# A graph layer's kernel: destinations of the edges spread by PE, a full last edge step, and a node bias added by VectorE

### Which function is being tuned?

```python
x = x + GNN(relu(layernorm(x)), edge_index, edge_attr)     # x: 50000 x 128, 12500 edges, f32
# GNN(x):
xn   = layernorm(x, g1, b1)
msg  = relu(xn[src] + edge_attr)
aggr = segment_sum(msg, dst, 50000)                        # dst is sorted
h    = (1 + eps_gin) * xn + aggr
h    = relu(h @ Wg1 + bg1) @ Wg2 + bg2
x    = x + h
f    = gelu(layernorm(x, g2, b2) @ Wf1 + bf1) @ Wf2 + bf2  # 128 -> 512 -> 128
return x + f
```

### Which lines change?

Edges: the broadcast load of the destinations in every step goes. Instead PE multiplies a column of dst_f, broadcast along the free axis, with the identity, four times a step, into a bank of PSUM, one step ahead of its use, and ScalarE's copy to dst_row reads that bank. The gathers and scatters of the last step address all 128 partitions; the index tile of that step is set to 0 ahead of the index loads, and the spare rows of the scatters go to dummy rows of the table. The weights and the first x are loaded after the table's fill has landed.

Nodes: the matmul that put the bias bg2 into ps_g goes, and VectorE adds the bias, laid out as 128x512, to h one period ahead of the addition that reads h. In VectorE's period the statistics of x2 (raw3) move ahead of the aggregation of raw2 and the variance that GpSimd's first power waits for.

```diff
--- before.py
+++ after.py
@@ -95,13 +95,8 @@
         g2_col = sb("g2_col", [P, 1])
         b2_col = sb("b2_col", [P, 1])
         bg1_col = sb("bg1_col", [P, 1])
-        ones_f32 = sb("ones_f32", [P, P])
-        ones = sb("ones", [P, P], f32r)
         bg2_rows = sb("bg2_rows", [P, P])
-        bg2_hi = sb("bg2_hi", [P, P], f32r)
-        bg2_lo = sb("bg2_lo", [P, P])
-        bg2_row1 = sb("bg2_row1", [P, P])
-        bg2_parts = sb("bg2_parts", [P, ROWS], f32r)
+        bg2_tiles = sb("bg2_tiles", [P, ROWS])
         bf2_col = sb("bf2_col", [P, 1])
         bf1_col = sb("bf1_col", [P, HC])
         bf1_all = sb("bf1_all", [P, HC])
@@ -123,7 +118,6 @@
         src_i = sb("src_i", [P, STEPS, TILES], i32)
         dst_i = sb("dst_i", [P, STEPS, TILES], i32)
         dst_f = sb("dst_f", [P, STEPS, TILES])
-        dst_row_i = [sb(f"dst_row_i{k}", [P, ROWS], i32) for k in range(ER)]
         attr = [sb(f"attr{k}", [P, TILES, P]) for k in range(ER)]
         us = sb("us", [P, TILES, P])
         ws = sb("ws", [P, TILES, P])
...
+        ps_dst = ps_h[0:2]
...
@@ -257,8 +252,6 @@
         def load_edges(eng, s):
             k, parts = s % ER, parts_of(s)
             first = s * ROWS
-            eng.dma_start(dst_row_i[k][0:parts, 0:parts * TILES],
-                          dst[first:first + parts * TILES].rearrange("(o n) -> o n", o=1).to_broadcast([parts, parts * TILES])).then_inc(edge_in[k], 16)
             eng.dma_start(attr[k][0:parts, :, :], edge_attr[first:first + parts * TILES, :].rearrange("(p j) f -> p j f", j=TILES)).then_inc(edge_in[k], 16)
 
         block = ctx.enter_context(nc.Block())
@@ -285,6 +278,7 @@
 
             def load_indices():
                 whole = (STEPS - 1) * ROWS
+                sp.wait_ge(last_set, 1)
                 for vector, there in ((src, src_i), (dst, dst_i)):
                     sp.dma_start(there[:, 0:STEPS - 1, :], vector[0:whole].rearrange("(s p j) -> p s j", p=P, j=TILES)).then_inc(index_in, 16)
                     sp.dma_start(there[0:LAST_P, STEPS - 1, :], vector[whole:EDGES].rearrange("(p j) -> p j", j=TILES)).then_inc(index_in, 16)
@@ -305,6 +299,8 @@
                 load_edges(sp, s)
             for part in range(FILL_PARTS):
                 fill_table(part)
+            for r in range(FR):
+                sp.wait_ge(table_filled[r], 16 * len(range(r, FILL_PARTS, FR)))
             load_weights()
 
             def load_x(g):
@@ -343,10 +339,10 @@
 
         @block.gpsimd
         def _(pool):
+            nc.gpsimd.memset(src_i[:, STEPS - 1, :], 0).then_inc(last_set, 1)
             nc.gpsimd.memset(ident[:, :], 0.0)
             nc.gpsimd.memset(before[:, :], 1.0)
             nc.gpsimd.memset(ones_f[:, :], 1.0)
-            nc.gpsimd.memset(ones_f32[:, :], 1.0)
             nc.gpsimd.memset(neg_half[:, :], -0.5)
             nc.gpsimd.iota(dummy_row[:, :], [[1, TILES]], base=NODES, channel_multiplier=TILES,
                            allow_small_or_imprecise_dtypes=True).then_inc(consts_set, 1)
@@ -358,18 +354,18 @@
 
 
             def gather_x(s, j):
-                k, parts = s % GR, parts_of(s)
+                k = s % GR
                 if s == 0 and j == 0:
                     pool.wait_ge(index_in, 16 * 4)
                 if s >= GR and j == 0:
                     pool.wait_ge(es_raw, s - GR + 1)
                     pool.wait_ge(es_u, s - GR + 1)
                 nc.gpsimd.nop(nofuse=True)
-                nc.gpsimd.indirect_dma_start(xs[k][0:parts, j, :], None, x,
-                                             bass.IndirectOffsetOnAxis(src_i[0:parts, s, j:j + 1], 0)).then_inc(gathered[k], 16)
+                nc.gpsimd.indirect_dma_start(xs[k][:, j, :], None, x,
+                                             bass.IndirectOffsetOnAxis(src_i[:, s, j:j + 1], 0)).then_inc(gathered[k], 16)
 
             def scatter_sums(s):
-                k, parts = s % SR, parts_of(s)
+                k = s % SR
                 pool.wait_ge(es_where, s + 1)
                 pool.wait_ge(es_out, s + 1)
                 if s == 0:
@@ -379,8 +375,8 @@
                     pool.wait_ge(scattered, 16 * TILES * s)
                 nc.gpsimd.nop(nofuse=True)
                 for j in range(TILES):
-                    nc.gpsimd.indirect_dma_start(table, bass.IndirectOffsetOnAxis(where_i[k][0:parts, j:j + 1], 0),
-                                                 sums[k][0:parts, j, :], None, compute_op=ALU.add).then_inc(scattered, 16)
+                    nc.gpsimd.indirect_dma_start(table, bass.IndirectOffsetOnAxis(where_i[k][:, j:j + 1], 0),
+                                                 sums[k][:, j, :], None, compute_op=ALU.add).then_inc(scattered, 16)
 
             for q in range(LEAD * TILES):
                 gather_x(q // TILES, q % TILES)
@@ -442,13 +438,12 @@
                 if message is not None:
 
                     s, parts = message, parts_of(message)
-                    act.wait_ge(edge_in[s % ER], 32 * (s // ER + 1))
+                    act.wait_ge(es_spread, s + 1)
                     if s >= 1:
                         act.wait_ge(es_same, s)
-                    nc.scalar.activation(dst_row[0:parts, :, 0:parts],
-                                         dst_row_i[s % ER][0:parts, 0:parts * TILES].rearrange("p (q j) -> p j q", j=TILES), ACT.Copy).then_inc(es_row, 1)
+                    nc.scalar.activation(dst_row[0:parts, :, 0:parts], ps_dst[s % 2][0:parts, :].rearrange("p (j q) -> p j q", j=TILES)[:, :, 0:parts],
+                                         ACT.Copy).then_inc(es_row, 1)
                     if s + ER < STEPS:
-                        act.wait_ge(es_row, s + 1)
                         act.wait_ge(es_attr, s + 1)
                         load_edges(nc.scalar, s + ER)
                 if stat is not None:
@@ -656,6 +651,9 @@
                     dve.wait_ge(es_move, s + 1)
                     if s >= SR:
                         dve.wait_ge(scattered, 16 * TILES * (s - SR + 1))
+                    if s == STEPS - 1:
+                        nc.vector.tensor_copy(where_i[s % SR][:, :], dummy_row[:, :]).then_inc(es_rest, 1)
+                        dve.wait_ge(es_rest, 1)
                     nc.vector.tensor_tensor(where_i[s % SR][0:parts, :], move[0:parts, :], dst_f[0:parts, s, :], ALU.add).then_inc(es_where, 1)
                 if stat is not None:
 
@@ -665,7 +663,7 @@
                         last_raw = nc.vector.bn_stats(e_raw2[0:parts, j, :], us[0:parts, j, :])
                     last_raw.then_inc(es_raw2, 1)
 
-                    dve.wait_ge(edge_in[s % ER], 32 * (s // ER + 1))
+                    dve.wait_ge(edge_in[s % ER], 16 * (s // ER + 1))
                     if s >= 1:
                         dve.wait_ge(es_pre, s)
                     nc.vector.tensor_tensor(attr_b[0:parts, :, :], attr[s % ER][0:parts, :, :],
@@ -699,19 +697,13 @@
             nc.vector.tensor_tensor(wf1_lo[:, :], wf1_g[:, :], wf1_hi[:, :].bitcast(f32), ALU.subtract)
             for c in range(SPLIT):
                 nc.vector.tensor_copy(wf2_hi[:, c, :], wf2[:, c, :])
-            nc.vector.tensor_copy(ones[:, :], ones_f32[:, :])
-            nc.vector.tensor_copy(bg2_hi[:, :], bg2_rows[:, :]).then_inc(prep, 1)
+            for j in range(TILES):
+                last_tile = nc.vector.tensor_copy(bg2_tiles[:, j * P:(j + 1) * P], bg2_rows[:, :])
+            last_tile.then_inc(prep, 1)
             dve.wait_ge(prep, 4)
             for c in range(SPLIT):
-                nc.vector.tensor_tensor(wf2_lo[:, c, :], wf2[:, c, :], wf2_hi[:, c, :].bitcast(f32), ALU.subtract)
-            nc.vector.tensor_tensor(bg2_lo[:, :], bg2_rows[:, :], bg2_hi[:, :].bitcast(f32), ALU.subtract).then_inc(prep, 1)
-            dve.wait_ge(prep, 5)
-            nc.vector.tensor_scalar(bg2_row1[:, :], bg2_lo[:, :], ident[:, 1:2], None, ALU.mult).then_inc(parts_ready, 1)
-            dve.wait_ge(parts_ready, 1)
-            for j in range(TILES):
-                last_part = nc.vector.scalar_tensor_tensor(out=bg2_parts[:, j * P:(j + 1) * P], in0=bg2_hi[:, :].bitcast(f32), scalar=ident[:, 0:1],
-                                                           in1=bg2_row1[:, :], op0=ALU.mult, op1=ALU.add)
-            last_part.then_inc(parts_ready, 1)
+                last_lo = nc.vector.tensor_tensor(wf2_lo[:, c, :], wf2[:, c, :], wf2_hi[:, c, :].bitcast(f32), ALU.subtract)
+            last_lo.then_inc(prep, 1)
             dve.wait_ge(bf1_folded, 1)
             nc.vector.tensor_tensor(bf1_all[:, :], ps_y[:, 0:HC], bf1_col[:, :], ALU.add).then_inc(prep, 1)
 
@@ -730,7 +722,7 @@
 
                     g = norm2
                     dve.wait_ge(n_psg, g.done())
-                    dve.wait_ge(n_h, g.done())
+                    dve.wait_ge(n_hb, g.done())
                     if g.low >= 2:
                         dve.wait_ge(n_xn2, g.done(back=2))
                         dve.wait_ge(n_res, g.done(back=2))
@@ -748,6 +740,12 @@
                     if g.low >= 1:
```

(42 more changed lines are left out.)

### What did one profiled run look like?

One profiled execution on the slowest core, in us unless ns is written; L12 is line 12 of the kernel. 1 busy time (PEld: TensorE's weight loads), 2 busy tenths in 40 slices (PEclk: granted clock), 3 DMA queues, 4 the chain that ended last, 5 costly groups with the idle time before them and its releaser, 6 DMA issues.

```text
span 1300.9 us, 25619 instructions
## 1 busy us (share of the span) xinstructions
PE 1087.0 (84%) x5468; PEld 841.3 (65%) x5468; DVE 1024.2 (79%) x5028; ACT 914.3 (70%) x1967; POOL 1128.7 (87%) x1192
## 2 busy tenths in 40 slices
PE   0788645245029999999999999999999999999998
PEld 0677645245016777777777777777777777777775
DVE  4999954345138898898989898988888898989882
ACT  2444422111018998989898999999998989898995
POOL 5765788787658999999999999999999999999995
PEclk9977885565558999999999999999999999999999
DMA  8996544333321222222222222222222222222220
GB/s 285 412 413 173 102 87 56 40 35 28 28 45 46 94 80 89 82 87 90 80 97 73 97 73 97 73 97 74 96 81 89 84 85 90 79 97 73 97 73 34
DMA packets 85984, 130.29 MB, mean 100 GB/s; under 512 B 20318, under 2 KB 34023, under 8 KB 85944
## 3 DMA queue, kind: packets, MB, share of 16 engines
q1 hardware_dynamic: 59212, 106.36, 23.8%
q0 software_dynamic: 20864, 12.85, 6.9%
q10 hardware_dynamic: 5868, 10.64, 2.7%
HBM read 71.47 MB, written 58.30 MB: 100 GB/s over the span
## 4 chain that ended last, share of the span: by engine, by line
PE 69%; POOL 11%; DVE 10%; issue 5%; DMA 4%; ACT 1%; SPq 0%; DVEq 0%; POOLq 0%; ACTq 0%
PE ps_h L881 21%; PE ps_y L896 13%; POOL aggregate_table L382 9%; PE ps_g L940 7%; PE ps_a L927 7%; PE ps_zy L863 7%; PE ps_y L891 4%; PE ps_y L893 4%; PE ps_y L892 3%; PE ps_x L863 3%; DMA aggregate_table<-sums,where_i 3%; PE ps_g L937 2%; DVE same L623 2%; DVE pre L651 1%; DVE ws L687 1%
## 5 line engine op out<-in xcount | busy, mean ns | idle before, releaser
L498 ACT ACTIVATE hT<-ps_h,bf_all 128x512 f32<-128x512 f32 x392 | 270.0, 689 | 7.3 <-PE ps_h L881 1.1
L398 POOL TENSOR_TENSOR hT_lo<-hT,hT_hi 128x512 fp32r<-128x512 f32 x196 | 246.3, 1276 | 3.3 <-ACT hT_hi L503 3.3
L382 POOL DMA_INDIRECT aggregate_table<-sums,where_i x100 | 166.1, 1661 | 61.0 <-issue 30.3
L430 POOL TENSOR_SCALAR xn<-x,r,nb 128x128 f32<-128x128 f32 x392 | 198.2, 518 | 19.8 <-POOL nb L424 19.8
L896 PE MATMUL ps_y<-hT,wf 128*128 128x512 f32 x392 | 200.4, 593 | 1.3 <-ACT hT L498 1.3
L415 POOL TENSOR_TENSOR r<-var,neg_half 128x8 f32<-128x8 f32 x98 | 162.6, 1659 | 26.1 <-DVE var L761 24.7
L881 PE MATMUL ps_h<-xT_hi,wf_hi 128*128 128x512 f32 x392 | 172.4, 440 | 0.6 <-DVE xT_lo L750 0.6
L817 DVE SCALAR_TENSOR_TENSOR z<-w,r,tab 128x128 f32<-128x128 f32 x392 | 123.9, 374 | 45.7 <-DMA tab<-aggregate_table 45.6
L881 PE MATMUL ps_h<-xT_lo,wf_hi 128*128 128x512 f32 x392 | 155.7, 397 | 0.0
L881 PE MATMUL ps_h<-xT_hi,wf_lo 128*128 128x512 f32 x392 | 155.0, 396 | 0.0
L503 ACT ACTIVATE hT_hi<-ps_h,bf_all 128x512 fp32r<-128x512 f32 x196 | 133.9, 683 | 0.0
(11 more groups left out here) (115 smaller groups left out, 2643.7 us busy)
## 6 DMA issues: line engine op xcount, KB each, us to landing
aggregate_table<-fill_rows SPq DMA_DIRECT2D x25, 1024.0 KB, 14.0
xn<-x_dram SPq DMA_DIRECT2D x98, 256.0 KB, 2.9
tab<-aggregate_table SPq DMA_DIRECT2D x98, 256.0 KB, 2.7
out_dram<-y SPq DMA_DIRECT2D x98, 256.0 KB, 2.0
dst_row_i<-dst_dram ACTq DMA_DIRECT2D x20, 256.0 KB, 3.7
attr<-edge_attr_dram ACTq DMA_DIRECT2D x20, 256.0 KB, 4.2
aggregate_table<-sums,where_i POOLq DMA_INDIRECT x100
dst_row_i<-dst_dram SPq DMA_DIRECT2D x4, 256.0 KB, 5.7
```

The source lines that it names most:

```text
L382: nc.gpsimd.indirect_dma_start(table, bass.IndirectOffsetOnAxis(where_i[k][0:parts, j:j + 1], 0), sums[k][0:parts, j, :], None, compute_op ...
L398: nc.gpsimd.tensor_tensor(hT_lo[:, c, :], hT[:, c, :], hT_hi[:, c, :].bitcast(f32), ALU.subtract).then_inc(n_gelu_lo, 1)
L430: last_xn2 = nc.gpsimd.tensor_scalar(xn2[g.slot(2)][:, j, :], x2[g.slot(2)][:, j, :], r3[:, j:j + 1], nb3[:, j:j + 1], ALU.mult, ALU.add)
L498: nc.scalar.activation(hT[:, c, :], ps_h[c % 3][:, :], ACT.Gelu, bias=bf1_all[:, c:c + 1]).then_inc(n_gelu, 1)
```

### How long did it take before?

| | |
|---|---|
| median of 3 runs | 1302.58 us (1301.81 to 1304.97) |
| the profiled execution's own time | 1302.67 us |
| its span | 1300.9 us |
| PE busy | 1087.0 us (84%) |
| PE weight loads | 841.3 us (65%) |
| VectorE busy | 1024.2 us (79%) |
| ScalarE busy | 914.3 us (70%) |
| GpSimd busy | 1128.7 us (87%) |
| chain that ended last | PE 69%, POOL 11%, DVE 10%, issue 5%, DMA 4% |

### Did it help?

Run time stayed within half a per cent, down by 0.2%.

| | before | after |
|---|---|---|
| median | 1304.47 us (1301.81 to 1305.59, 12 runs) | 1300.92 us (1299.56 to 1304.33, 12 runs) |
| ratio after to before | | 0.998, 95% interval 0.9971 to 0.9989 |
| span of the profiled execution | 1300.9 us | 1298.8 us |
| first z of the node stage that has waited for the table (load issued on the last scatter's landing) | 377.95 us | 357.46 us |
| node stage, from there to the end | 922.95 us | 941.3 us |

So the kernel became faster by 0.2%: the edge stage gained 20.5 us in the profiled executions and the node stage gave 18.4 us back. The 9.39 us is the distance between two xT_lo instructions of VectorE, 58 groups apart: (1024.08 - 479.41) / 58.

A forecast was written before the change was run, and what follows sets the result against it. Bound by GpSimd's chain of waits in the edges and by never-idle PE in the node groups. Edges 18 us plus nodes 16 us make 34 us: 1302.6 - 34 = 1268.6, say 1269 us, range 1260 to 1284.

The forecast's parts named there:

- the edges: Edge stage, up to about 370 us: fewer loads and a full last step gain 18 us together.
- the time of a node group: Node stage: a group takes 9.04 us, GpSimd's chain, instead of 9.20; 98 x 0.16 = 16 us gained.
- The slower way named in the prediction: Node stage: addition and moved statistics lengthen the ring through VectorE and GpSimd to 9.44 us a group; 1308 us in all.
- The bias matmul: Node stage: it holds the chain for 0.23 us in each group, so removing it gains 22.5 us at most.
- The broadcast loads that went: Edge stage, before the first scatter: 15 loads of 256 KB fewer gain about 9 us, at most 11 us.
- The full last step: Edge stage, last step: scatters and the last landing about 7 us shorter, its four gathers another 2.4 us.
- The spread of the destinations by PE and the copy of it by ScalarE: Edge stage: both were claimed to be off the path, with no size given.

### Why was the prediction right on the edges and wrong on the time?

The forecast was 1269 us, range 1260 to 1284; the kernel took 1300.92 us, against 1304.47 before. "Faster" was right by 0.2%; the size was off by 32 us.

**The main cause: an addition that starts just ahead of GpSimd's power.** VectorE's new 128x512 addition of the bias has two inputs in SBUF and stands directly behind the variance that GpSimd's power waits for (the 128x8 instruction that raises variances to -0.5). In the group read at 707 us it starts 0.15 us ahead of the power, and the power takes 2.03 us in the mean instead of 1.65. GpSimd had 0.16 us to spare in a node group of 9.20 us and so sets the pace at 9.39: 98 x 0.19, about 18 us given back. Shown by two runs: with the addition moved behind VectorE's second variance, so that the power starts first, the power took 1.65 us, a group 9.08 us and the kernel 1271.3 us; with three one-input statistics instructions of the same length in the addition's place (the bias left out) the power took 1.65 us again, a group 9.04 us, and the kernel 1268.0 us. The addition's own 0.6 us of VectorE's time costs nothing: left out altogether the kernel took 1274.6 us. In the Trainium skill, SBUF — State Buffer, SBUF: two separate sides, a VectorE instruction with two SBUF inputs and a GpSimd instruction that reads SBUF compete for one shared pair of ports, and whichever starts first has the pair for the whole instruction. The traces agree that the second input decides (power 2.03 us with it, 1.65 without) and that the order of starts decides (2.03 us and 1.65 with the same addition). They differ on the length of the hold: a power that started 0.29 us ahead of the addition ran 1.65 us, and the addition, which ran wholly within it, took its usual 0.69 us, so the power did not hold it. The measurement decides here.

**The step that failed: the time of a node group.** The prediction added up the durations of the trace of before, VectorE's with 0.61 us more (said to be about 9.0 us; its own terms, 9.20 - 0.75 + 0.61, give 9.06) and GpSimd's less its one wait (9.04 us), and took 9.04. Both sums hold only if each instruction keeps its length in its new neighbourhood. The power grew by 0.38 us. VectorE's variance, caught in GpSimd's residual addition (res), grew too, from 0.16 to 0.52 us, but that cost no time: it took 0.47 us in the kernel of 1271.3 us as well. 16 us of gain were forecast for this term, and it lost 18.4 us. The sum was good as a floor: with the collision out of the way the groups took 9.04 and 9.08 us. That the kernel of 1271.3 us comes so near the forecast is in part luck: its node stage gained some 11 us and not 16, its edge stage 20 and not 18.

**The slower way named in the prediction** had the right two engines, VectorE and GpSimd, and 9.44 us for a group against 9.39 measured, but for a wrong reason: it let the power wait longer for VectorE's moved statistics. The power waits less than before (no wait for the variance is left, where it was 0.16 us a group). With the statistics back in their old place, behind the variance, and the addition directly behind them, a group took 9.44 us and the kernel 1304.6 us: the variance then came into GpSimd's residual addition and took 1.04 us, and GpSimd's second power waited 0.31 us for what follows it. With the statistics back and the addition behind the second variance a group took 9.63 us and the kernel 1320.3 us: the addition then caught the second power (1.31 us instead of 1.01), and the two GpSimd operations behind it (nb and the four xn) were longer by 0.25 us together. So the move of the statistics helps, wherever the addition stands: 1300.9 us against 1304.6, and 1271.3 against 1320.3.

**The bias matmul** that the change took out held PE for 0.23 us a group, and 0.23 was said to be the most it could give; PE's own group without it, 9.20 - 0.23 = 8.97 us, is an estimate. In the changed kernel none of it is seen, as GpSimd's 9.39 us set the pace; with the addition moved behind the second variance 0.12 us of it came through (9.20 to 9.08).

**The edges** were right, with the parts a little small: 18 us forecast, 20.5 us by the traces, and 20.2 us with the edges' part of the change alone (1281.99 us against 1302.2 for the kernel before). The broadcast loads that went were priced at 9 us, at most 11 by the end of the gathers, and the first scatter came 10.3 us earlier (by then 14 of the loads had been issued in the kernel before, and not 15 as said). The last transfer of the table's fill was issued 9.9 us earlier (80.2 us instead of 90.1), before a load of weights was issued in either kernel, so most of it is due to the loads that went; what moving the weights and the first x behind the fill adds, the prediction gave no price, and no run shows it alone. The full last step was forecast at 6 us up to the last scatter and 3.4 us on its landing, and 6.9 and 3.3 were measured: its scatters took 1.55 us each instead of 2.73, its four gathers 4.1 us together instead of 6.5. The spread of the destinations by PE and the copy of it by ScalarE stand nowhere in the chain of the edge stage.

### What carries over to other kernels?

When VectorE and GpSimd are both near the period, don't add up durations alone: list VectorE's instructions with two SBUF inputs and GpSimd's instructions that read SBUF, and look who starts first in each pair that meets. A two-input addition directly behind the producer that GpSimd waits for starts ahead of the consumer, unless it waits for something else itself (so in 95 of 97 groups here), and holds it; put a one-input instruction there. Look again after each move, since the whole pattern shifts: of four orders of the same instructions here, the fastest took 1271 us and the slowest 1320. A held instruction shows as a longer duration and not as a wait, so compare the mean length of each instruction before and after.

### What did the runs show of the hardware?

- Held times follow the partner's end: VectorE's 128x4 variance took 0.16 us alone and 0.52 or 1.04 us when it met GpSimd's 1.31 us residual addition, in each case until that ended (707.11 and 707.08; 706.85 and 706.82).
- A GpSimd power on 128x8 was lengthened only by an addition that had started first: 1.65 us with the addition 0.29 or 0.39 us behind its start, 2.03 us and 2.18 us with the addition 0.15 and 0.02 us ahead.
- Indirect DMAs over 128 partitions were quicker to issue than those of 53: 1.55 us against 2.73 for the scatters of the last step, with landings of the last one in 3.37 against 6.67 us (the spare rows of the 128 go to dummy rows of the table).
